# Causal masks moved from TensorE products into VectorE's maximum passes, and to GpSimd in the second layer

**Profile.** The page is one execution under the profiler, slowest core; times in us unless marked ns, Lnnn a source line. Parts: engine busy times, 40 slices in busy tenths (PEclk is TensorE's granted clock), DMA queues, the critical chain, the costliest instruction groups (busy, mean ns, idle before and its releaser), DMA issues. The chain is left out here.

```text
span 1753.4 us, 26241 instructions
## 1 busy us (share of the span) xinstructions
PE 1557.8 (89%) x9634; PEld 1055.1 (60%) x9634; DVE 972.3 (55%) x1752; ACT 727.5 (41%) x1298; POOL 836.6 (48%) x1070
## 2 busy tenths in 40 slices
PE   6779998899887789999999999867999999989786
PEld 4445555565554477878878878634565565555365
DVE  6566667567555667541321413466666766756547
ACT  3356646556644534321121212124654653644410
POOL 5236537537434747786284482331441531631233
PEclk9899999999998989999999999979999999999898
DMA  5455556565676483230130240345334445356531
GB/s 183 140 125 144 141 135 160 146 171 141 163 216 172 136 270 109 84 108 6 59 104 7 94 141 6 101 135 151 105 98 118 114 118 143 104 168 184 138 121 72
DMA packets 160400, 220.48 MB, mean 126 GB/s; under 512 B 16657, under 2 KB 122385, under 8 KB 156305
## 3 DMA queue, kind: packets, MB, share of 16 engines
q1 hardware_dynamic: 151312, 187.61, 37.9%
q0 software_dynamic: 5120, 29.36, 5.2%
q10 hardware_dynamic: 3840, 1.84, 0.4%
HBM read 151.91 MB, written 66.06 MB: 124 GB/s over the span
## 5 line engine op out<-in xcount | busy, mean ns | idle before, releaser
L925 DVE TENSOR_REDUCE m_a_fm<-banks 128x1 f32<-128x512 f32 (+1 forms) x512 | 278.8, 548 | 140.8 <-PE banks L1197 140.8
L1191 PE MATMUL banks<-m_a_ks,m_a_qs 96*128 96x512 bf16 (+3 forms) x1024 | 259.7, 310 | 40.0 <-DVE m_a_fm L925 23.6
L1236 PE MATMUL banks<-m_a_qs,m_a_ks 99*128 99x512 bf16 (+3 forms) x1024 | 235.1, 307 | 36.7 <-DMA m_a_qs<-m_a_mneg 31.3
L925 DVE TENSOR_REDUCE m_a_bm<-banks 128x4 f32<-128x512 f32 x256 | 175.4, 685 | 123.4 <-PE banks L1197 121.8
L784 ACT ACTIVATE m_a_pt<-banks 128x512 f32<-128x512 f32 x256 | 152.1, 594 | 181.5 <-PE banks L1242 179.9
L1236 PEld LDWEIGHTS banks<-m_a_qs,m_a_ks 99*128 99x128 bf16 x1024 | 91.1, 99 | 208.6 <-issue 99.7
L786 ACT ACTIVATE m_a_pt<-banks 128x768 f32<-128x768 f32 x256 | 207.4, 810 | 3.7 <-PE banks L1242 3.5
L1266 PE MATMUL banks<-m_a_pt,m_a_vaug 128*17 128x512 f32 (+3 forms) x2048 | 179.2, 445 | 4.7 <-ACT m_a_pt L786 2.7
L122 PE MATMUL banks<-m_x_hi,m_part 128*128 128x512 f32 x448 | 177.3, 396 | 5.8 <-DVE m_pl L1674 5.8
L124 PE MATMUL banks<-m_x_hi,m_part 128*128 128x512 f32 x448 | 175.7, 392 | 0.0
L123 PE MATMUL banks<-m_x_lo,m_part 128*128 128x512 f32 x448 | 175.6, 392 | 0.0
(11 more groups left out here) (245 smaller groups left out, 3278.0 us busy)
## 6 DMA issues: line engine op xcount, KB each, us to landing
m_a_qs<-q_planes SPq DMA_DIRECT2D x64, 192.0 KB
m_a_ks<-k_planes SPq DMA_DIRECT2D x64, 192.0 KB
x<-m_y SPq DMA_DIRECT2D x44, 256.0 KB, 3.1
m_a_wpiece<-in_w SPq DMA_DIRECT2D x84, 128.0 KB, 3.6
m_a_wpiece<-in_mean_w SPq DMA_DIRECT2D x84, 128.0 KB, 6.9
m_raw<-in_w SPq DMA_DIRECT2D x21, 512.0 KB, 8.2
m_raw<-in_mean_w SPq DMA_DIRECT2D x21, 512.0 KB, 8.2
q_planes<-m_pl SPq DMA_DIRECT2D x24, 384.0 KB, 2.8
```

Of the source, the lines that this page charges most:

```text
L925: dve.tensor_reduce(out, ps[0][:, c0:c0 + n * k].rearrange("p (a k) -> p a k", k=k), AX.X, ALU.max).then_inc(s_read, 1)
L1191: return pe.matmul(ps[0][:, S_AT[i]:S_AT[i] + P * (i + 1)], qs[0:ROWS, q % RING, c0 + i * P:c0 + (i + 1) * P], ks[0:ROWS, q % RING, c0:c0 ...
L1236: return pe.matmul(ps[1][:, ST_AT[j]:ST_AT[j] + T - P * j], ks[0:rows, q % RING, c0 + j * P:c0 + (j + 1) * P], qs[0:rows, q % RING, c0 + P ...
```

**Old kernel.**

- three runs: 1749.30, 1741.62, 1753.17 us; median 1749.3
- profiled execution: 1755.19 us, span 1753.4 us
- busy share of the span: PE 89%, PEld 60%, VectorE 55%, ScalarE 41%, GpSimd 48%
- granted TensorE clock, mean: 0.955 of full speed

**Reference program.**

```python
q, k = rope(proj(wq)), rope(proj(wk)); v = proj(wv)
scores = einsum('bnth,bnsh->bnts', q, k) / sqrt(16)
scores = where(tril(ones(T, T)), scores, -inf)      # -1e30 in layer 0
attn = softmax(scores, axis=-1)
out = einsum('bnts,bnsh->bnth', attn, v)
x = layernorm(x + out.reshape(B, T, C) @ wo.T)
x = layernorm(x + ffn(x))                           # gated in layer 0, 4-bit weights in layer 1
```

**Patch.** The masks of the first scores (queries in partitions) go from TensorE to VectorE: each `tensor_reduce` becomes a `tensor_tensor_reduce` that adds a constant bf16 tile `later` to the region in PSUM, writes the sum back in place, and keeps its maximum. It covers each region by itself, four passes per head, so the small tile `bm` and the two operations that folded it per four heads go. In the second layer (`select`) the masks of the second scores go too: GpSimd overwrites the exponentials above the diagonal with zeros, in two `affine_select` per head (384 and 128 columns), `values` waits for those (`kept`), and its first part stands behind the scores of the step and not ahead of `scores_t`. The first layer keeps its mask products in `scores_t`.

```diff
+            def keep_earlier(G):
+                pool.wait_ge(exp_done, 2 * G + 2)
+                blocks = pt[:, G % PTR, :].rearrange("p (a k) -> p a k", k=P)
+                pool.affine_select(blocks[:, 0:9:4, :], blocks[:, 0:9:4, :], [[0, 3], [1, P]], ALU.is_ge, 0.0, 0, -1)
+                pool.affine_select(blocks[:, 5, :], blocks[:, 5, :], [[1, P]], ALU.is_ge, 0.0, 0, -1).then_inc(kept, 1)
...
             for s in range(S_END):
+                if select and 0 <= s - LAG - 1 < NH:
+                    keep_earlier(s - LAG - 1)
                 if s % 4 == 0 and 4 <= s <= NH:
                     max_planes(s // 4 - 1)
...
-            def row_max(G, part, out, c0, n, k):
+            def row_max(G, part, i):
+                c = P * (i + 1)
+                region = ps[0][:, S_AT[i]:S_AT[i] + c]
                 dve.wait_ge(s_done, 3 * G + part + 1)
-                dve.tensor_reduce(out, ps[0][:, c0:c0 + n * k].rearrange("p (a k) -> p a k", k=k),
-                                  AX.X, ALU.max).then_inc(s_read, 1)
+                ins = dve.tensor_tensor_reduce(region, region, later[:, T - c:T], 1.0, LOWEST, ALU.add, ALU.max,
+                                               fm[:, G // QUAD % 2, G % QUAD, i:i + 1])
+                if i != 2:
+                    ins.then_inc(s_read, 1)
...
-                    row_max(s, 0, fm[:, Q % 2, h, 3:4], 0, 1, T)
+                    row_max(s, 0, 3)
...
-                    row_max(s, 1, bm[:, h, :], NB, 4, P)
-                    row_max(s, 2, fm[:, Q % 2, h, 1:2], 2 * NB, 1, 2 * P)
-                    if h == 3:
-                        dve.wait_ge(s_read, 3 * s + 3)
-                        dve.tensor_reduce(fm[:, Q % 2, :, 2], bm[:, :, 0:3], AX.X, ALU.max).then_inc(fmax_done, 1)
-                        dve.tensor_copy(fm[:, Q % 2, :, 0], bm[:, :, 3]).then_inc(fmax_done, 1)
+                    row_max(s, 1, 2)
+                    row_max(s, 1, 0)
+                    row_max(s, 2, 1)
...
                 if part == 0:
...
-                    one(3, True)
-                    mask(384, P).then_inc(s_done, 1)
+                    one(3).then_inc(s_done, 1)
                 elif part == 1:
-                    one(2, True)
-                    one(0, False)
-                    mask(768, 2 * P).then_inc(s_done, 1)
+                    one(2, stop=False)
+                    one(0, start=False).then_inc(s_done, 1)
                 else:
...
-                    one(1, True)
-                    mask(1152, P).then_inc(s_done, 1)
+                    one(1).then_inc(s_done, 1)
...
+                if select:
+                    one(0).then_inc(st_done, 1)
+                else:
+                    one(0, stop=False)
+                    mask(0, P).then_inc(st_done, 1)
...
                 if part == 0:
-                    pe.wait_ge(exp_done, 2 * QUAD * (Q + 1))
+                    if select:
+                        pe.wait_ge(kept, QUAD * (Q + 1))
+                    else:
+                        pe.wait_ge(exp_done, 2 * QUAD * (Q + 1))
...
                 Q, part = divmod(s - 11, 4)
-                if 0 <= Q < NQUADS and part < 3:
+                if 0 <= Q < NQUADS and part < 3 and not (select and part == 0):
                     values(Q, part)
                 if 0 <= s - LAG < NH:
                     scores_t(s - LAG)
                 if s < NH:
                     scores(s, 1)
                     scores(s, 2)
+                if 0 <= Q < NQUADS and part == 0 and select:
+                    values(Q, 0)
```

More of the change, by code:

```diff
@@ L39 @@
 EPS = 1e-5
+LOWEST = -3.0e38
 BESIDE = 21
@@ L293, in attention_phase @@
         wpiece = sb("wpiece", 204800, [P, SLOTS, 2, PIECE])
-        mneg = sb("mneg", 208896, [3 * QUAD * TT, 2, P], BF16)
-        masks = sb("masks", 209408, [P, 2, 2 * P], BF16)
+        mneg = sb("mneg", 146432, [3 * QUAD * TT, 2, P], BF16)
+        masks = sb("masks", 208896, [P, 2 * P], BF16)
+        later = sb("later", 209408, [P, T], BF16)
         identb = sb("identb", 210432, [P, P], BF16)
         fm = sb("fm", 210688, [P, 2, QUAD, TT])
-        bm = sb("bm", 210816, [P, QUAD, 4])
         mp = sb("mp", 210880, [P, 3, QUAD * TT], BF16)
@@ L305, in attention_phase @@
         following = pairs is None
+        select = following
         def planes(n, i=None):
@@ L347, in attention_phase @@
         v_copied = sem("v_copied")
-        s_done, s_read, fmax_done = sem("s_done"), sem("s_read"), sem("fmax_done")
+        s_done, s_read = sem("s_done"), sem("s_read")
         mp_step, mp_done, maxt_done, max_neg = sem("mp_step"), sem("mp_done"), sem("maxt_done"), sem("max_neg")
@@ L351, in attention_phase @@
         st_done, exp_done, pv_done, pv_read = sem("st_done"), sem("exp_done"), sem("pv_done"), sem("pv_read")
+        kept = sem("kept")
         rec_done, un_done = sem("rec_done"), sem("un_done")
@@ L470, in _ @@
             sp.dma_start(ident[:, :], ident_in).then_inc(const_in, 16)
-            sp.dma_start(at[:, :], mask_in).then_inc(const_in, 16)
+            sp.dma_start(at[:, :], mask_in[:, 0:T]).then_inc(const_in, 16)
+            sp.dma_start(un[:, 0:8, :].rearrange("p a b -> p (a b)"), mask_in[:, T:T + 2 * P]).then_inc(const_in, 16)
             if split_x:
@@ L602, in max_planes @@
                 f = fm[:, Q % 2, :, :].rearrange("p h i -> p (h i)")
-                pool.wait_ge(fmax_done, 2 * Q + 2)
                 pool.wait_ge(s_read, 3 * QUAD * (Q + 1))
@@ L816, in _ @@
                 if n == 2:
-                    act.wait_ge(const_in, 32)
+                    act.wait_ge(const_in, 48)
                     act.activation(identb[:, :], ident[:, :], ACT.Copy).then_inc(consts, 1)
-                    act.activation(flat(masks), at[:, :], ACT.Copy).then_inc(consts, 1)
+                    act.activation(later[:, :], at[:, :], ACT.Copy).then_inc(consts, 1)
+                    act.activation(masks[:, :], un[:, 0:8, :].rearrange("p a b -> p (a b)"), ACT.Copy).then_inc(consts, 1)
                 if split_x and 4 <= n < 4 + KT:
@@ L1023, in _ @@
                 if s < NH:
+                    if s == 0:
+                        dve.wait_ge(consts, 4)
                     if h == 0 and Q >= 2:
                         dve.wait_ge(mp_done, Q - 1)
-                    row_max(s, 0, fm[:, Q % 2, h, 3:4], 0, 1, T)
+                    row_max(s, 0, 3)
                 n = qk_at(s - 4)
@@ L1044, in _ @@
                 if s < NH:
-                    if h == 0 and Q >= 1:
-                        dve.wait_ge(fmax_done, 2 * Q)
-                    row_max(s, 1, bm[:, h, :], NB, 4, P)
-                    row_max(s, 2, fm[:, Q % 2, h, 1:2], 2 * NB, 1, 2 * P)
-                    if h == 3:
-                        dve.wait_ge(s_read, 3 * s + 3)
-                        dve.tensor_reduce(fm[:, Q % 2, :, 2], bm[:, :, 0:3], AX.X, ALU.max).then_inc(fmax_done, 1)
-                        dve.tensor_copy(fm[:, Q % 2, :, 0], bm[:, :, 3]).then_inc(fmax_done, 1)
+                    row_max(s, 1, 2)
+                    row_max(s, 1, 0)
+                    row_max(s, 2, 1)
                 if following and 0 <= s - 2 < 6 + TT:
@@ L1188, in scores, with one @@
                 q, c0 = G // QUAD, G % QUAD * T
-                def one(i, start):
+                def one(i, start=True, stop=True):
                     return pe.matmul(ps[0][:, S_AT[i]:S_AT[i] + P * (i + 1)],
@@ L1193, in one @@
                                      ks[0:ROWS, q % RING, c0:c0 + P * (i + 1)],
[L1194 to L1198, removed]
+                                     start=start, stop=stop, skip_group_check=True)
                 if G >= 1:
@@ L1233, in scores_t, with one @@
                 rows = ROWS + 3
-                def one(j, start):
+                def one(j, start=True, stop=True):
                     return pe.matmul(ps[1][:, ST_AT[j]:ST_AT[j] + T - P * j],
@@ L1238, in one @@
                                      qs[0:rows, q % RING, c0 + P * j:c0 + T],
-                                     start=start, stop=False, skip_group_check=True)
+                                     start=start, stop=stop, skip_group_check=True)
                 def mask(a, n):
-                    return pe.matmul(ps[1][:, a:a + n], identb[:, :], masks[:, 1, 0:n],
+                    return pe.matmul(ps[1][:, a:a + n], identb[:, :], masks[:, 0:n],
                                      start=False, stop=True, skip_group_check=True)
-                one(0, True)
-                mask(0, P).then_inc(st_done, 1)
+                if select:
[3 more added lines that the diff above has]
+                    mask(0, P).then_inc(st_done, 1)
                 if G >= 1:
                     pe.wait_ge(exp_done, 2 * G)
[L1249 to L1253, removed]
+                one(3, stop=False)
+                if select:
+                    one(1, start=False)
+                    one(2).then_inc(st_done, 1)
+                else:
+                    one(1, start=False, stop=False)
```

(7 more changed lines are left out.)

**After the run.** About level: a run takes 0.33% less time than it did.

The changed kernel takes 1741.0 us in the median (1736.1 to 1747.3, 20 runs) against 1747.9 us (1741.6 to 1754.6, 20 runs): a ratio of 0.9967, 95% interval 0.9953 to 0.9981. That is 6.8 us, 0.4%. The profiled execution has a span of 1739.2 us.

A forecast was written before the change was run, and what follows sets the result against it. TensorE was taken to bound the attention steps; mask products cost it 54 us in first scores and 27 in second, 81 at most. About half realised, 41 us, gave 1749 - 41 = 1708 us, range 1672 to 1752.

The forecast's parts named there:

- the 81 us: Both layers' attention: mask products hold TensorE 54 us in first scores, 27 in second; 81 at most, given constant work.
- one stretch of the second layer: Second layer's steady attention: TensorE busy 96.8 of 100 us at full clock, VectorE 67.2, GpSimd 35.5; 3.9 us per head.
- the halving: Whole kernel: about half of the 81 us realised, 41 us, most of it in the second layer.
- near 70%: Second layer: GpSimd's load with the selection, 512 columns per head at about 1.2 us, ahead of splitting the maxima.
- that cover: Second layer: with the first part of values behind scores_t, the negated maxima's DMA wait is less covered; no size given.
- VectorE's price: First scores: one more pass adds 0.1 to 0.3 us per head; VectorE reaches some 2.8 of about 3.5 us.
- a slow fused pass: First scores: if half as long again as a plain maximum, VectorE needs 3.7 us per head; about 1785 us total.
- 0.21 us per three products: Attention scores: one head's two small and one large mask products cost TensorE 0.05, 0.05 and 0.11 us between starts.

**Why the prediction was wrong.**

Forecast were 1708 us, 41 us faster, with 0.70 for a gain of over 1%; the range of 1672 to 1752 us held the measured 1741.0 us, but the gain is 6.8 us, a sixth of the forecast. **The step that failed is "I take about half of the 81 us as realised".** The 81 us were what the mask products held TensorE for, and the prediction took one stretch of the second layer, where TensorE was busy 96.8 of 100 us, as the state of both attentions. It named GpSimd's selection and the later place of the first product of exponentials and values (`values`), and gave neither a time of its own.

What the runs showed in its place: TensorE's time came free as forecast, and three quarters of it turned into waits. In the two attentions its busy time fell by 71.8 us, their length by 17.1 us, and its idle time grew by 54.7 us. Of the waits the runs priced two causes, the selection with the moved `values` (19 us) and the first layer's loads (about 11 us). They ruled out a third, the fused addition on VectorE. With the two causes away the change was worth 33 us, not far from the 41 us forecast: the halving covered most of the rest and lacked these two terms.

**The main cause that runs show: GpSimd's selection and the place of `values`, 19 us.** With the selection left out and `values` in its old place, everything else as changed, the kernel took 1722.3 us (0.9859 of the kernel before, against 0.9967 with it; by the intervals 19 us is known to about 8). Two more pairs of kernels that differ in the same way, one with plain maxima and one without the first layer's work on loaded pieces, gave 21 and 15 us; in the second layer alone the three pairs differ by 12.7, 22.3 and 17.8 us. The prediction had the selection as load, 1.2 us per head and "near 70%" of GpSimd; it is 0.84 us per head, and GpSimd is busy 54.1 of 100 us. So it is not the load that costs.

The price lies in one step of every four, that in which a group of four heads begins its second scores and the first part of `values` of an earlier group stands (a step is one head; `s` mod 4 = 3). These 31 steps of the second layer take 129.7 us before, 146.1 us after and 120.3 us after without the selection, by the starts of the heads' 512-column products; in the two other pairs they take 148.9 against 117.0 us and 148.0 against 121.4 us. TensorE's waits in that attention before (us in total, times, longest):

```profile
PE banks L1236 <- DMA m_a_qs<-m_a_mneg: 14.5, 5, 5.7
PE banks L1191 <- DVE m_a_fm L925: 9.9, 6, 4.4
PE banks L122 <- ACT m_a_work L758: 7.5, 12, 1.5
```

and after:

```profile
PE banks L1242 <- DMA m_a_qs<-m_a_mneg: 26.1, 7, 7.4
PE banks L1204 <- DVE m_a_fm L939: 14.4, 15, 4.8
PE banks L123 <- ACT m_a_work L769: 12.6, 12, 1.7
PE banks L1282 <- POOL m_a_pt L622: 10.4, 9, 1.3
```

The first and the last line after are the two sides of the price. First, `values` waits 10.4 us for the selection. GpSimd works through one queue, and the selection waits there for the exponentials and for its turn. One of the nine waits, by engine: the exponentials end at 1244.16 us, the selection starts 1.9 us later behind two other operations, and TensorE stands 1.26 us.

```profile
1243.35 0.81 ACT L797 ACTIVATE m_a_pt<-banks 128x768 f32<-128x768 f32 x1
...
1244.29 1.27 POOL L676 TENSOR_TENSOR m_a_work<-m_a_work 128x512 f32<-128x512 f32 x1
1245.52 0.62 POOL L629 TENSOR_TENSOR m_a_un<-m_a_u,m_a_rec 128x256 f32<-128x256 f32 x1
1246.09 0.52 POOL L621 TENSOR_SCALAR_AFFINE_SELECT m_a_pt<-m_a_pt 128x384 f32<-128x384 f32 x1
1246.56 0.29 POOL L622 TENSOR_SCALAR_AFFINE_SELECT m_a_pt<-m_a_pt 128x128 f32<-128x128 f32 x1
...
1246.90 1.05 PE L1282 MATMUL banks<-m_a_pt,m_a_vaug 128*17 128x512 f32 x8 [1.26 <-POOL m_a_pt L622]
```

Over the whole second attention GpSimd has time to wait for the exponentials all the same:

```profile
POOL m_a_pt L621 <- ACT m_a_pt L797: 149.9, 67, 9.4
```

Second, the second scores wait 11.6 us more for the DMA that brings the negated maxima, since the first part of `values`, about 1 us, no longer stands ahead of them (the prediction named that cover as lost, and set no price on it). Without the selection the first wait is gone and the second is at 18.7 us. The other suspect, that the selection delays GpSimd's splitting of the maxima and so this DMA, is not seen in the trace: in six of the 32 groups of heads the splitting starts some 3.1 us after the last maximum, but TensorE does not wait for the DMA in any of those six; in the six groups with the longest waits it starts 0.12 us after the last maximum, as it does without the selection. How the 19 us divide between the selection and the place of `values` was not tried by a run.

Fused maxima alone, with the mask products kept in the second scores, took 0.9929 of the kernel before, against 0.9967 for the whole change, with intervals that just touch: the selection costs at least about what the second mask products were worth.

**The first layer hangs on loads, and not on TensorE alone: about 11 us.** Half of the first scores lie there, 27 us of the 81, and its attention gained 1.6 us. GpSimd's longest waits in it, after:

```profile
POOL m_a_wpiece L689 <- DMA m_a_wpiece<-in_mean_w: 182.0, 47, 14.9
POOL m_a_mp L610 <- DVE m_a_fm L939: 48.3, 10, 14.2
```

GpSimd stands 182 us in front of pieces of feed-forward weights that have not landed, with the attention's own work behind them in its queue. With GpSimd's and ScalarE's work on the pieces left out, loads kept, that attention took 496.7 us and not 535.4 before the change, and 486.9 us and not 533.9 after it, and the change was worth 18.1 us in all (1713.2 to 1695.1 us). That is 11 us more than with the pieces, by the intervals known to about 8 us; the first layer's own gain went from 1.6 to 9.8 us, in single executions of which two with the same program can differ by 7 us. The page's slices showed the difference ahead of the run: in the first layer TensorE's digits are mostly 7 to 9, in the second 9 through most of it. The prediction quoted the second and summed over both.

**VectorE's price was forecast, and the fused addition cost nothing.** The prediction added 0.1 to 0.3 us per head and feared a slow fused pass. VectorE's busy time grew by 42.8 us over 256 heads, 0.17 us per head, and a fused pass takes 697 ns for 512 columns, a plain maximum 687. With plain maxima in place of the fused passes (no mask in the first scores at all) the kernel took 1742.5 us, the same; and with the selection left out as well, 1721.7 against 1722.3 us. Both of those runs keep four passes per head, so what the fourth pass costs is not shown: TensorE's waits for the maxima grew from 23.6 to 35.3 us over the two layers, and were 31.4 us with plain maxima. Each of the 1024 passes in the trace has a readout behind it as an instruction of its own, 140 ns long. The Trainium skill states this in "VectorE: DVE Perf Modes", section "Two Vector instructions with no wait between them": an operation that also writes out its accumulator is two instructions. The trace agrees, with 1024 passes and 1024 readouts.

**The rest, 48 of the 81 us, went from wait to wait.** With the piece work and the selection both left out the change was worth 33 us (1713.2 to 1680.3 us). TensorE's busy time in the two attentions is then 76.8 us less, their length 36.5 us less, and its idle time 40.3 us more. In steps with little waiting the whole price came out: those with `s` mod 4 = 1 became 0.23 us shorter in the median in the first layer, where only the first masks went, and 0.50 us in the second, where both did; the prediction had 0.21 us per three products. Steps with `s` mod 4 = 0 gained about 0.2 us in both layers. Those with `s` mod 4 = 2 gained nothing in the median; in them a projection waits for the rotary swap of the one before it in the only PSUM bank for projections. The same step before, and after (timeline, the wait in brackets):

```profile
1404.77 0.19 PEld L122 LDWEIGHTS banks<-m_x_hi,m_wq_hi 128*128 128x128 f32 x1 [0.68 <-ACT m_a_work L758]
```

```profile
1401.03 0.19 PEld L123 LDWEIGHTS banks<-m_x_hi,m_wq_hi 128*128 128x128 f32 x1 [1.14 <-ACT m_a_work L769]
```

The time of the mask products is found again in the wait, which grew from 0.68 to 1.14 us. But with this wait taken away in both kernels these steps gained 0.17 to 0.31 us, and the change as a whole was worth 35.6 us and not 33: the waits for the maxima, for the DMA and for the split of a tile were then 31.6 us longer in the changed kernel than in the one before. A single cause for this remainder was not found, and it stays open. The clock may have a part in it: over the whole attentions the granted share went from 0.95 to 0.93 and from 0.95 to 0.94 as TensorE's idle time grew, 0.02 of 534 and 0.01 of 490 us, an estimate of 11 and 5 us of full-speed time; whether those would have been won at a steady clock was not tried.

In the stretch where TensorE was 96.8% busy before, its weight loads were busy 58.5%. The Trainium skill ("Perfetto Trace Analysis", section "Identifying the Most-Contended Engine") states that matmul busy share is not a good measure of how close a kernel is to its roofline, and names the busy share of the weight loads as one to use instead. The trace agrees that the first was no measure of the time to be won: 71.8 us of it went for 17.1 us of shorter attentions.

**What to carry to other kernels.**

In this kernel, work taken from the busiest engine was worth its issue time only in the steps where little else was waited for: list that engine's waits per stage and per kind of step, and take a step that already has one at zero. Before work is moved to an engine with time to spare, ask what stands ahead of it in that engine's queue, who waits for it, and what has to move in the busy engine's own order to make room for it; here 0.84 us of selection per head on an engine busy 35%, with the product that was moved for its sake, cost about 19 us. And read each stage for itself: the rows that set the sum here came from one of two, and the other hung on loads through another engine's queue.

**What the runs showed of the hardware.**

A fused add-and-maximum with its result in PSUM took 697 ns for 512 columns, 564 for 384, 463 for 256 and 329 for 128, a plain maximum of the same regions 685, 540, 414 and 279 ns. Its readout of 140 ns runs beside the next pass: four passes and readouts of 1280 columns took 1.94 us from 1305.01 to 1306.95 us, where their durations add up to 2.6 us. GpSimd's selection of 384 columns took 529 ns, its multiplication of 256 columns 622 ns. Mask products of 128 and 256 columns, 0.22 to 0.27 us each by their rows, held TensorE for 0.24 us for all three of one head.
